# Depthwise products of a transposed-attention kernel: tiles of 64 x 32 instead of 128 x 64 on TensorE, with a reordered start and end

## The chip, the core and the metric

One NeuronCore of a Trainium2 chip runs one program. It has a TensorE (PE, matmuls into PSUM, fed by weight loads, PEld), a VectorE (DVE), a ScalarE (ACT), a GpSimd (POOL) and a SyncE (SP, which here issues nearly all DMAs). The metric is the device time of one execution, in microseconds (us); smaller is better.

## The reference

The input x is (4, 192, 64, 64) in float32: four images of 192 channels. Cut to what matters:

```python
x = x + conv_ref(group_norm(x, 32 groups))          # out = residual + block

def conv_ref(x):                                    # B=4, C=192, L=4096, 8 heads of 24 channels
    xn = layernorm_over_channels(x, ln1_w, ln1_b)
    q = dwconv3x3(conv1x1(xn, wq), dwq)             # the same for k and v
    q = q / max(norm(q over L), 1e-12)              # the same for k
    attn = softmax(einsum('bndl,bnel->bnde', q, k) * scale)      # 24 x 24 a head
    out = einsum('bnde,bnel->bndl', attn, v)
    return layernorm_over_channels(out, ln2_w, ln2_b)
```

The depthwise 3x3 convolution has its own nine taps for each channel. For q and k it is done on TensorE, for v on VectorE.

## The kernel before

**Chunks and steps.** Each image is cut into four chunks of 16 rows (1024 pixels), so there are 16 chunks. A step d (from -3 to 17) treats several chunks at different stages of a pipeline: chunk d+3 is normalised by group and centred, chunk d+2 gets its layernorm factor and its 1x1 convolutions, chunk d its depthwise products, its transposes and its share of the Gram matrix q k^T, and chunk d-4 the second layernorm and the residual. Steps 4, 8, 12 and 16 are softmax steps: the Gram matrix of an image is complete then. Steps 1, 5 and 9 are group-norm steps, in which the statistics of the next image are turned into factors.

**The order on TensorE** is written out by hand, one line of words for each kind of step (`EVEN`, `ODD`, `SOFT`, and `ORDERS` for the first and last). ACT walks the same words and evacuates what PE wrote.

```python
EVEN = "o0 o1 o2 d0 var d1 T0 d2 T1 c0 ovar T2 c1 c2 mean gram c3"
ODD = "gm d0 var d1 gv T0 d2 ovar T1 c0 T2 c1 c2 mean gram c3 c4"
SOFT = "n d0 rk var d1 at T0 d2 o0 T1 o1 c0 T2 o2 c1 mean c2 ovar gram c3"
```

- `c0` to `c2` are 1x1 convolutions for q and k (128 channels each), `c3` and `c4` for v, in `conv` (L1129; the split one, four tiles of 64 x 64, is L1123).
- `d0` to `d2` are the depthwise products of 128 channels of q and k, in `depthwise` (L1144); `T0` to `T2` the transposes of their results, in `turn` (L1158); `gram` the products over pixels (L1170).
- `mean`, `var`, `ovar`, `gm`, `gv` are sums over channels by a matmul with a constant matrix into the one PSUM bank `stat` (L1111, L1104, L1106). Each may start only when the one before it has been read.
- `n`, `rk`, `at` belong to the softmax (L1199, L1204 and L1206, L1213 and L1215), `o0` to `o2` are attention times v (L1187, L1191), for a pair of chunks.

Words `o`, `d`, `T` and `c` write into three PSUM slots of two banks, used in turn: a word may start when the word three places before it has been evacuated (`slot_free`).

**The depthwise products.** ACT writes the convolved rows into padded planes `Yq`, split by row and column parity. SP copies them by DMA into `P3` so that the 128 partitions hold 16 channels times 8 shifts (`replicate`: six copies of a tile as soon as its old content is used, `EARLY`, and two when the next chunk's convolution is there, `LATE`). A stationary operand `wdw` of 128 x 64 holds the taps; its 64 columns are 4 output positions times 16 channels. Each matmul streams 256 columns.

**VectorE** has its own program for each step: sums of squares (`sum_squares`), bn_stats (`statistics`), the first taps of v (`tap_pair`, nine of them a step), `normalise` (after the layernorm factor of ACT), more taps, the second layernorm and the residual of an older chunk (`finish`), and `center`. Group-norm stages and softmax stages stand in between. What `center` writes is squared by ACT (`square`), and this square is what `sum_squares` of the next step adds; PE's `var` needs that sum, ACT's factor needs `var`, `normalise` the factor, and the convolutions `normalise`.

**ScalarE** also takes the sums of squares of q and k (`norm`, four instructions with an accumulator for each word `c`), and applies the group norm (`affine`, after `T1`, as soon as `gn_b` is there).

**GpSimd** adds groups for `mean` and adds squares of the outputs (`sum_out`).

**The end.** After the taps of the last step, DVE, PE and ACT run the last softmax, the outputs of chunks 10 to 15 and their layernorms:

```python
    CH - 2: "d0 d1 T0 d2 T1 T2",
    CH - 1: "d0 gram@14 d1 T0 d2 T1 T2 gram",
    CH: "n o0@10 rk o1@10 at o2@10",
    CH + 1: "o0@12 ovar@10 o1@12 ovar@11 o2@12 o0@14 ovar@12 o1@14 ovar@13 o2@14 ovar@14 ovar@15",
```

Of the kernel before, what the change touches and what calls it, by code (L numbers as in the profile page):

```python
# [24 lines left out]
CG = 16  # L25
NG = 8
# [31 lines left out]
def stats_of(d):  # L58
# [61 lines left out]
def build(nc, x, wq, wk, wv, dwq, dwk, dwv, scale, ln1_w, ln1_b, ln2_w, ln2_b, out):  # L120
    ctx = ExitStack()
    with ctx:
# [13 lines left out]
        wdw = sb("wdw", [128, 24, 2, 64])  # L136
# [52 lines left out]
        dk = osq[0:32, 1, 0:384].rearrange("p (u c) -> p u c", u=12)  # L189
# [33 lines left out]
        o_mm = sem("o_mm"); o_done = sem("o_done"); ow_last = sem("ow_last"); x3_in = [sem(f"x3_in{g}") for g in range(3)]; osum_half = sem("osum_half"); osum_done = sem("osum_done"); ovar_done = sem("ovar_done")  # L223
# [14 lines left out]
        def square_of(q, g):  # L238

            return late_sq[:, (q - LATE_OUT) // 2, g] if q >= LATE_OUT else osq[:, min(g, 1)]  # L240

# [43 lines left out]
        def slot_free(tok):  # L285
# [4 lines left out]
            what, n, c = RING[at]  # L290
            return {"o": (o_done, out_n(c, n)), "d": (devac_done, c * NQ + n + 1),
# [30 lines left out]
        def _(sp):  # L322
# [52 lines left out]
            for d in range(FIRST_STEP, CH):  # L375
                e = d + 1
                for t in range(NQ):
                    if in_range(e):
# [10 lines left out]
                if d < 0:  # L389
                    load_stats(stats_of(d + 1))  # L390
# [20 lines left out]
        def _(pool):  # L411
# [21 lines left out]
                                    pattern=[[-64, 2], [-1, CG]], channel_multiplier=1).then_inc(const_done, 1)  # L433
# [7 lines left out]
            for pos in range(1, 4):  # L441
                nc.gpsimd.affine_select(out=fold[:], in_=fold[:], compare_op=ALU.not_equal, fill=1.0, base=-CG * pos,
                                        pattern=[[-64, 2], [-1, CG]], channel_multiplier=1).then_inc(const_done, 1)
# [43 lines left out]
            sum_out(LATE_OUT)  # L487
            pool.wait_ge(o_done, out_n(CH - 2, 1))
            late = square_of(CH - 2, 0)
            nc.gpsimd.tensor_tensor(late, late, square_of(CH - 2, 1), ALU.add).then_inc(osum_half, 1)  # L490

        @block.scalar
        def _(act):
# [134 lines left out]
            def norm(c, t):  # L628
# [99 lines left out]
        def _(dve):  # L728
# [259 lines left out]
            for d in range(CH):  # L988
# [16 lines left out]
                else:  # L1005
                    if ln:
                        sum_squares(d + 2)
# [276 lines left out]
```

## Time and profile before

| | |
|---|---|
| median of three runs | 668.9 us (667.9 to 669.7) |
| the profiled execution | 668.4 us, of which its span is 666.7 |
| busy: PE, DVE, ACT, POOL | 617.3, 478.6, 433.1, 97.8 us |
| depthwise matmuls in the trace (L1144) | 1536, in 48 units of 32, busy 178.8 us |
| mean granted TensorE clock | 0.97 of full speed |
| DMA | 100.33 MB, mean 150 GB/s |

All durations come from one profiled execution. "Busy" of PE is the time in which a matmul was under way; matmuls overlap, so the pace of a unit is read from the start of a word to the start of the next. The span runs from the first to the last instruction, and the device time has 1.7 us around it.

### The profile page before, as it was taken

How to read it: one execution, taken by the hardware profiler on the slowest of the kernel's cores; microseconds unless marked ns; L12 is line 12 of the kernel's file. 1: busy time of each engine (PE TensorE's matmuls, PEld its weight loads, DVE VectorE, ACT ScalarE, POOL GpSimd, SP SyncE). 2: the span in 40 equal slices, each digit the busy share in tenths (PEclk: the TensorE clock that was granted, in tenths of full speed). 3: DMA queues.
4: the chain of work that ended last, by engine and by line, in shares of the span. 5: the costliest groups of instructions: out<-in, count | busy, mean ns of one | idle time of the engine just before them, and what ended most of it. 6: DMA issues, size and time to landing. Idle time of an engine off the chain costs nothing.

```text
span 666.7 us, 10990 instructions
## 1 busy us (share of the span) xinstructions
PE 617.3 (93%) x4084; PEld 328.5 (49%) x4084; DVE 478.6 (72%) x527; ACT 433.1 (65%) x940; POOL 97.8 (15%) x97
## 2 busy tenths in 40 slices
PE   2897899999999989999999999999999999998962
PEld 1632556555555345455556345455556355675210
DVE  2674488687957669649996669549886569398586
ACT  1446385958584956859594866859494876766661
POOL 3000020302030502122020312022020310000040
PEclk9679899999999999999999999999999999999995
DMA  9427886769648686379858565378538455674175
GB/s 200 68 47 156 172 191 159 148 148 190 151 94 174 133 205 163 85 194 209 212 120 203 103 163 165 87 195 214 141 85 212 94 131 159 168 209 110 28 187 145
DMA packets 86428, 100.33 MB, mean 150 GB/s; under 512 B 13604, under 2 KB 63336, under 8 KB 86376
## 3 DMA queue, kind: packets, MB, share of 16 engines
q1 hardware_dynamic: 85680, 99.19, 63.6%
q8 instruction: 33, 0.54, 0.4%
q10 hardware_dynamic: 696, 0.45, 0.3%
q14 instruction: 19, 0.16, 0.1%
HBM read 35.11 MB, written 12.58 MB: 72 GB/s over the span
## 4 chain that ended last, share of the span: by engine, by line
PE 76%; DVE 10%; ACT 5%; issue 3%; DMA 2%; SPq 2%; POOL 0%; ACTq 0%; DVEq 0%; POOLq 0%
PE slot L1129 23%; PE slot L1144 20%; PE stat L1111 7%; PE slot L1158 6%; PE slot L1187 6%; PE gs L1170 5%; PE slot L1123 3%; PE slot L1191 3%; DMA qkT<-in_L_conv_wv_dram 2%; DVE z L831 1%; SPq L361 1%; DVE vt L831 1%; DVE xs L831 1%; ACT Yq L597 1%; PE slot L1064 1%
## 5 line engine op out<-in xcount | busy, mean ns | idle before, releaser
L1144 PE MATMUL slot<-P,wdw 128*64 128x256 f32 x1536 | 178.8, 387 | 3.0 <-issue 3.0
L1129 PE MATMUL slot<-z,wT 64*128 64x512 f32 x768 | 178.9, 604 | 1.1 <-DVE z L823 0.7
L831 DVE SCALAR_TENSOR_TENSOR vt<-Yv,dw_v,vt 128x1024 f32<-128x1024 f32 x120 | 168.6, 1405 | 1.8
L1144 PEld LDWEIGHTS slot<-P,wdw 128*64 128x64 f32 x1536 | 108.6, 138 | 72.8 <-issue 24.2
L666 ACT ACTIVATE acc<-slot 128x1024 f32<-128x1024 f32 x48 | 49.3, 1026 | 102.2 <-PE slot L1144 102.2
L1129 PEld LDWEIGHTS slot<-z,wT 64*128 64x128 f32 x768 | 70.6, 187 | 84.8 <-issue 82.0
L831 DVE SCALAR_TENSOR_TENSOR vs<-Yv,dw_v,vs 128x1024 f32<-128x1024 f32 x56 | 71.6, 1278 | 10.6 <-ACT Yv L626 10.6
L472 POOL TENSOR_TENSOR gsum<-z 128x512 f32<-128x512 f32 x13 | 27.5, 2112 | 308.2 <-ACT z L531 308.2
L637 ACT ACTIVATE acc<-acc 128x256 f32<-128x256 f32 x168 | 68.0, 426 | 0.0
L597 ACT ACTIVATE Yq<-slot,bias 128x512 f32<-128x512 f32 x96 | 60.8, 693 | 0.0
L1158 PEld LDWEIGHTS slot<-ident,acc 128*128 128x128 f32 x384 | 41.9, 141 | 23.2 <-issue 22.1
L674 ACT ACTIVATE qkT<-slot 128x1024 f32<-128x1024 f32 x48 | 49.0, 1021 | 5.2 <-PE slot L1158 5.2
L1158 PE MATMUL slot<-ident,acc 128*128 128x128 f32 x384 | 52.0, 278 | 0.2
L1170 PEld LDWEIGHTS gs<-qkT 128*96 128x96 f32 x512 | 45.8, 165 | 9.1 <-issue 7.7
L823 DVE TENSOR_TENSOR z<-z,rstd 128x1536 f32<-128x1536 f32 x16 | 28.1, 1756 | 27.4 <-ACT rstd L545 27.4
L1170 PE MATMUL gs<-qkT 128*96 128x96 f32 x512 | 46.3, 248 | 1.1 <-ACT qkT L674 1.1
L1187 PE MATMUL slot<-vt,attn_t 128*64 128x512 f32 x180 | 43.7, 603 | 0.0
L871 DVE TENSOR_TENSOR ow<-ow,rstd 128x1536 f32<-128x1536 f32 x12 | 24.7, 2055 | 20.0 <-ACT rstd L560 20.0
L818 DVE TENSOR_TENSOR z<-z,stat 128x1536 f32<-128x1536 f32 x16 | 28.0, 1751 | 13.8 <-PE stat L1111 13.8
L637 ACT ACTIVATION_READ_ACCUMULATOR acc<-acc 128x1 f32 x168 | 35.5, 211 | 0.0
L801 DVE TENSOR_TENSOR sq<-sq 128x512 f32<-128x512 f32 x16 | 11.0, 690 | 25.5 <-ACT sq L537 25.5
L651 ACT ACTIVATE ow<-slot,vec 128x1024 f32<-128x1024 f32 x18 | 20.1, 1117 | 13.7 <-PE slot L1191 13.6
(176 smaller groups left out, 661.7 us busy)
## 6 DMA issues: line engine op xcount, KB each, us to landing
P<-Yq SPq DMA_DIRECT2D x384, 132.0 KB, 3.2
z<-in_x_dram SPq DMA_DIRECT2D x30, 384.0 KB, 5.7
xr<-in_x_dram SPq DMA_DIRECT2D x26, 384.0 KB, 7.1
xs<-in_x_dram SPq DMA_DIRECT2D x24, 384.0 KB, 5.7
out_dram<-xr SPq DMA_DIRECT2D x24, 384.0 KB, 5.9
qkT<-in_x_dram SPq DMA_DIRECT2D x4, 384.0 KB, 6.5
out_dram<-qkT SPq DMA_DIRECT2D x4, 384.0 KB, 4.2
xr<-in_x_dram SPq DMA_DIRECT2D x6, 128.0 KB, 11.1
```

The source lines that it names most:

```text
L597: last = nc.scalar.activation(planes(t, b, x * (2 * PLANE + QP), [[PLANE + 1, 2], [QP, K2], [1, 32]]), ps[:, :].rearrange("p (a x c y) -> ...
L637: last = nc.scalar.activation(spare, acc[t][:, p], ACT.Square, accum_out=nsq[:, 4 * t + p, c % 4:c % 4 + 1])
L666: nc.scalar.activation(acc[t][:, :, :].rearrange("p a b -> p (a b)"), slot_of(tok)[:, :], ACT.Copy).then_inc(devac_done, 1)
L674: nc.scalar.activation(qkT[:, :, :, 128 * t:128 * t + 128].rearrange("p k q x -> p (k q) x"), slot_of(tok)[:, :].rearrange("p (r x) -> p r ...
L823: nc.vector.tensor_tensor(zb[:, :, :], zb[:, :, :], spread(rstd[:, :]), ALU.mult).then_inc(z_done, 1)
L831: nc.vector.scalar_tensor_tensor(out=o, in0=src, scalar=wcol, in1=o, op0=ALU.mult, op1=ALU.add).then_inc(done if n == ROUNDS else step, 1)
L1111: nc.tensor.matmul(stat[:, :], mean_bd[:, :], src, start=True, stop=True).then_inc(done, 1)
L1129: last = nc.tensor.matmul(dst[:, HN * j:HN * j + HN], wT[half(j), g, 128 * t:128 * t + 128], zb[half(j), g, :], start=(g == 0), stop=(g == ...
L1144: last = nc.tensor.matmul(dst[64 * i:64 * i + 64, PX * p:PX * p + PX], wdw[:, NG * t + g, dd, :], P3[:, t, g, :].rearrange("p (a e) -> p a ...
L1158: last = nc.tensor.transpose(at, acc[t][:, p, 128 * k:128 * k + 128], ident[:, :])
L1170: last = nc.tensor.matmul(gs[0:P, P * h:P * h + P], q, kk, start=(d % 4 == 0 and k == 0 and pos == 0 and h == 0), stop=(d % 4 == 3 and k = ...
L1187: nc.tensor.matmul(dst[half(j), HN * i:HN * i + HN], attn_t[:, b, cols], v_tile[:, HN * j:HN * j + HN], start=True, stop=False, tile_posit ...
```

## The change

A depthwise product is cut into tiles of 64 rows by 32 columns: 64 partitions of `P3` hold 8 channels times 8 shifts, and the 32 columns are 4 positions times 8 channels. Eight tiles (2 halves of the rows by 4 places of the columns) stand in the array at once, each half of the rows writing its own PSUM bank. The number of matmuls doubles, their columns stay 256. `wdw` has half its size, and what is derived from the order of channels follows: the strides of `turn`, `fold`, the places of `nsq`, and the diagonal `dk`, which gets a buffer of its own.

With it come: the group-norm stages 1 to 3 ahead of bn_stats and the first taps; the load of chunk 6's statistics moved behind the first copies into `P3`; a new order of the last two steps (`o0@10` into step 15, `ovar@10` ahead of the use of the attention); the squares of chunks 10 to 15 added by DVE (or by accumulating on PE, `sum_in_two_parts`) instead of POOL; and the last pair's output written bank by bank, so that the squares of chunk 14 are complete one unit earlier.

```diff
-    CH - 1: "d0 gram@14 d1 T0 d2 T1 T2 gram",
-    CH: "n o0@10 rk o1@10 at o2@10",
-    CH + 1: "o0@12 ovar@10 o1@12 ovar@11 o2@12 o0@14 ovar@12 o1@14 ovar@13 o2@14 ovar@14 ovar@15",
+    CH - 1: "d0 gram@14 d1 T0 o0@10 d2 T1 T2 gram",
+    CH: "n o1@10 rk o2@10 at ovar@10",
+    CH + 1: "o0@12 ovar@11 o1@12 o2@12 o0@14 ovar@12 o1@14 ovar@13 o2@14 ovar@14 ovar@15",
...
-        wdw = sb("wdw", [128, 24, 2, 64])
+        wdw = sb("wdw", [128, 24, 2, 32])
...
-        dk = osq[0:32, 1, 0:384].rearrange("p (u c) -> p u c", u=12)
+        dk = sb("dk", [32, 12, 32])
...
+        def last_banks(g):
+
+            return (((0, 0), (0, 1)), ((0, 2), (1, 2)), ((1, 0), (1, 1)))[g]
...
                         replicate(e, t, EARLY if e % 4 < 3 else EARLY + LATE)
+                    if t == NQ - 1 and d == -1:
+                        load_stats(6)
...
-                if d < 0:
+                if d in (-3, -1):
                     load_stats(stats_of(d + 1))
...
-            sum_out(LATE_OUT)
-            pool.wait_ge(o_done, out_n(CH - 2, 1))
-            late = square_of(CH - 2, 0)
-            nc.gpsimd.tensor_tensor(late, late, square_of(CH - 2, 1), ALU.add).then_inc(osum_half, 1)
...
-                    last = nc.scalar.activation(spare, acc[t][:, p], ACT.Square, accum_out=nsq[:, 4 * t + p, c % 4:c % 4 + 1])
+                    last = nc.scalar.activation(spare, acc[t][:, p], ACT.Square, accum_out=nsq[:, 4 * t + 2 * (p % 2) + p // 2, c % 4:c % 4 + 1])
...
+            def last_evacuate(g, ps):
+
+                banks = last_banks(g)
+                for n, (i, gg) in enumerate(banks):
+                    last = nc.scalar.activation(last_square(i, gg), ps[:, HN * n:HN * n + HN], ACT.Square)
+                last.then_inc(o_done, 1)
+                for n, (i, gg) in enumerate(banks):
+                    last = nc.scalar.activation(out_pair(CH - 2)[:, i, gg], ps[:, HN * n:HN * n + HN], ACT.Copy,
+                                                scale=vec[:, gg, 2:3])
+                last.then_inc(o_copied, 1)
...
-                            m = 32 * co + CG * ro
-                            v = taps[:, :, ro, eps:eps + 1].to_broadcast([128, 24, CG])
-                            i = sel16[:, :].rearrange("p (o c) -> p o c", o=1).to_broadcast([128, 24, CG])
-                            last = nc.vector.tensor_tensor(wdw[:, :, dd, m:m + CG], v, i, ALU.mult)
+                            m = CG * co + C8 * ro
+                            for h in range(2):
+                                v = taps[half(h), :, ro, eps:eps + 1].to_broadcast([64, 24, C8])
+                                i = sel16[half(h), C8 * h:C8 * h + C8].rearrange("p (o c) -> p o c", o=1).to_broadcast([64, 24, C8])
+                                last = nc.vector.tensor_tensor(wdw[half(h), :, dd, m:m + C8], v, i, ALU.mult)
...
+            def add_last_squares(i):
+
+                dve.wait_ge(o_done, out_n(CH - 2, 1 + i))
+                first = last_square(i, 0)
+                nc.vector.tensor_tensor(first, first, last_square(i, 1), ALU.add).then_inc(sq_half, 1)
+                dve.wait_ge(sq_half, i + 1)
+                nc.vector.tensor_tensor(first, first, last_square(i, 2), ALU.add).then_inc(osum_done, 1)
...
-                    if b > 0:
-                        dve.wait_ge(osum_done, min(2 * b, 5))
...
-                    nc.vector.tensor_tensor(dk, col, eye, ALU.mult).then_inc(dk_done, 1)
+                    for h in range(2):
...
                     if ln:
                         sum_squares(d + 2)
+                    if gn:
+                        for stage in range(1, 4):
+                            group_norm((d + 3) // 4, stage)
                     if stats_of(d):
                         statistics(stats_of(d))
                     tap_pair(d, 0)
...
-                if gn:
-                    group_norm((d + 3) // 4, 1)
...
-                    if gn:
-                        if n in (1, 2):
-                            group_norm((d + 3) // 4, n + 1)
-                        if n in (4, 5):
-                            group_norm((d + 3) // 4, n)
+                    if gn and n in (2, 4):
+                        group_norm((d + 3) // 4, 3 + n // 2)
...
-            for stage in range(1, 8):
+            for stage in range(1, 6):
                 softmax(B - 1, stage)
-            for g in (1, 2):
-                add_squares(CH - 6, g)
-            for q in range(CH - 6, CH - 3):
-                finish(q)
+            add_squares(CH - 6, 1)
+            for stage in range(6, 8):
+                softmax(B - 1, stage)
+            finish(CH - 6)
+            add_squares(LATE_OUT, 1)
+            scale_output(CH - 5)
+            add_squares(LATE_OUT, 2)
+            add_residual(CH - 5)
+            finish(CH - 4)
             scale_output(CH - 3)
-            add_squares(CH - 2, 2)
+            add_last_squares(0)
             add_residual(CH - 3)
-            dve.wait_ge(ow_last, 1)
+            add_last_squares(1)
             finish(CH - 2)
             finish_by_groups(CH - 1)
...
+            def sum_in_two_parts(tok):
...
+                nc.tensor.matmul(stat[:, :], mean_bd[:, :], square_of(CH - 6, 0)[:, cols], start=True, stop=False)
+                nc.tensor.matmul(stat[:, :], mean_bd[:, :], square_of(CH - 6, 2)[:, cols], start=False, stop=True).then_inc(ovar_done, 1)
...
-                for p in range(4):
+                for r in range(2):
                     for dd in range(2):
-                        for i in range(2):
-                            g = 2 * p + i
-                            last = nc.tensor.matmul(dst[64 * i:64 * i + 64, PX * p:PX * p + PX], wdw[:, NG * t + g, dd, :],
-                                                    P3[:, t, g, :].rearrange("p (a e) -> p a e", e=QP)[:, :, dd:dd + 32],
-                                                    start=(dd == 0), stop=(dd == 1), tile_position=(0, 64 * i))
+                        for k in range(4):
+                            for h in range(2):
+                                g, at = 4 * r + k, HN * h + PX * r
+                                last = nc.tensor.matmul(dst[32 * k:32 * k + 32, at:at + PX], wdw[half(h), NG * t + g, dd, :],
+                                                        P3[half(h), t, g, :].rearrange("p (a e) -> p a e", e=QP)[:, :, dd:dd + 32],
+                                                        start=(dd == 0), stop=(dd == 1), tile_position=(64 * h, 32 * k),
+                                                        skip_group_check=True)
...
-                    for p in range(4):
-                        at = dst[:, HN * k:HN * k + HN].rearrange("p (q g c) -> p g q c", q=4, c=CG)[:, 2 * p:2 * p + 2]
-                        last = nc.tensor.transpose(at, acc[t][:, p, 128 * k:128 * k + 128], ident[:, :])
+                    for h in range(2):
+                        for r in range(2):
+                            at = dst[:, HN * k:HN * k + HN].rearrange("p (q r g h c) -> p r h g q c", q=4, r=2, g=4, h=2)[:, r, h]
+                            last = nc.tensor.transpose(at, acc[t][:, 2 * h + r, 128 * k:128 * k + 128], ident[:, :])
```

## Rows read from the trace of the kernel before

**Rows 1.** The page, busy time of each engine in the span

```profile
PE 617.3 (93%) x4084; PEld 328.5 (49%) x4084; DVE 478.6 (72%) x527; ACT 433.1 (65%) x940; POOL 97.8 (15%) x97
```

**Rows 2.** Stretches: from:to length, busy (instructions) by engine, PEclk, DMA share, GB/s

```profile
102.75:195.11 92.36, 92.18 (x642) 52.50 (x640) 76.26 (x72) 65.68 (x153) 15.42 (x7) 1.00 0.72 157
351.90:501.31 149.41, 148.01 (x995) 77.81 (x993) 110.51 (x116) 106.89 (x233) 27.73 (x13) 1.00 0.59 151
247.82:254.10 6.28, 6.28 (x35) 3.03 (x35) 5.79 (x8) 1.32 (x2) 0.00 (x0) 0.73 0.88 220
...
398.83:403.60 4.77, 4.77 (x35) 2.58 (x36) 4.72 (x7) 1.34 (x3) 0.00 (x0) 1.00 0.83 248
```

**Rows 3.** PE in order of time, steps 5 and 9: start, length, what, [idle before]

```profile
247.82 1.54 PE L1111 MATMUL stat<-sq,mean_bd 128*128 128x512 f32 x2 [3.17 <-DVE gm L778]
...
398.83 1.10 PE L1111 MATMUL stat<-sq,mean_bd 128*128 128x512 f32 x2 [1.40 <-DVE gm L778]
```

**Rows 4.** The chain that ended last, from 578 us: start, length, what

```profile
578.01 1.28 DVE vs L831
...
611.05 0.23 PE gs L1199 x2
```

**Rows 5.** PE in order of time, steps 4, 6 and 8

```profile
202.72 0.56 PE L1204 MATMUL gs<-osq,ones 32*96 32x192 f32 x2
...
287.96 3.67 PE L1144 MATMUL slot<-P,wdw 128*64 128x256 f32 x32
...
346.23 2.85 PE L1129 MATMUL slot<-z,wT 64*128 64x512 f32 x12
349.00 2.81 PE L1123 MATMUL slot<-z,wT 64*64 64x512 f32 x24
...
351.90 3.67 PE L1144 MATMUL slot<-P,wdw 128*64 128x256 f32 x32
355.51 0.56 PE L1204 MATMUL gs<-osq,ones 32*96 32x192 f32 x2
...
366.86 1.89 PE L1187 MATMUL slot<-vt,attn_t 128*64 128x512 f32 x8
```

**Rows 6.** PE in order of time, two runs of short matmuls

```profile
20.37 0.69 PE L1070 MATMUL gs<-ident,acc 4*64 4x4 f32 x12
...
387.86 2.88 PE L1170 MATMUL gs<-qkT 128*96 128x96 f32 x32
```

**Rows 7.** DVE in order of time, step 0

```profile
79.04 1.88 DVE L767 BATCH_NORM_STATS2 bn<-xs 128x6 f32<-128x512 f32 x3 [8.81 <-DMA xs<-in_x_dram]
...
98.47 1.75 DVE L818 TENSOR_TENSOR z<-z,stat 128x1536 f32<-128x1536 f32 x1 [2.59 <-PE stat L1111]
```

**Rows 8.** SP's DMA queue in order of time, ahead of step 0

```profile
55.02 16.42 SPq L361 DMA_DIRECT2D P<-Yq  x24
```

**Rows 9.** ACT in order of time, end of step 7

```profile
349.12 0.26 ACT L608 ACTIVATE Yv<-Yv 128x64 f32<-128x64 f32 x1 [0.20 <-PE slot L1129]
...
349.48 1.11 ACT L612 ACTIVATE Yv<-slot,bias 128x1024 f32<-128x1024 f32 x1
351.88 0.26 ACT L619 ACTIVATE Yv<-zrow 64x64 f32<-64x64 f32 x1 [1.29 <-PE slot L1123]
```

**Rows 10.** DVE in order of time, steps 6 to 8 and 13

```profile
294.11 1.76 DVE L823 TENSOR_TENSOR z<-z,rstd 128x1536 f32<-128x1536 f32 x1 [8.34 <-ACT rstd L545]
...
317.59 0.69 DVE L801 TENSOR_TENSOR sq<-sq 128x512 f32<-128x512 f32 x1 [1.55 <-ACT sq L537]
...
345.67 1.74 DVE L818 TENSOR_TENSOR z<-z,stat 128x1536 f32<-128x1536 f32 x1
...
359.42 0.45 DVE L945 TENSOR_SCALAR smw<-sm,rden 96x96 f32<-96x96 f32 x2
...
545.46 0.69 DVE L803 TENSOR_TENSOR sq<-sq 128x512 f32<-128x512 f32 x1
```

More of the change, by code:

```diff
@@ L25 @@
 CG = 16
+C8 = 8
 NG = 8
@@ L222, in build @@
         xr_late = [sem(f"xr_late{i}") for i in range(4)];
-        o_mm = sem("o_mm"); o_done = sem("o_done"); ow_last = sem("ow_last"); x3_in = [sem(f"x3_in{g}") for g in range(3)]; osum_half = sem("osum_half"); osum_done = sem("osum_done"); ovar_done = sem("ovar_done")
+        o_mm = sem("o_mm"); o_done = sem("o_done"); o_copied = sem("o_copied"); sq_half = sem("sq_half"); x3_in = [sem(f"x3_in{g}") for g in range(3)]; osum_half = sem("osum_half"); osum_done = sem("osum_done"); ovar_done = sem("ovar_done")
         ln2_step = sem("ln2_step"); r2_done = sem("r2_done"); fin_done = sem("fin_done")
@@ L290, in slot_free @@
             what, n, c = RING[at]
+            if what == "o" and c == CH - 6 and n == 2:
+                return o_copied, 1
+            if what == "o" and c == LATE_OUT and n == 2:
+                return o_copied, 2
             return {"o": (o_done, out_n(c, n)), "d": (devac_done, c * NQ + n + 1),
@@ L441, in _ @@
             for pos in range(1, 4):
-                nc.gpsimd.affine_select(out=fold[:], in_=fold[:], compare_op=ALU.not_equal, fill=1.0, base=-CG * pos,
-                                        pattern=[[-64, 2], [-1, CG]], channel_multiplier=1).then_inc(const_done, 1)
+                nc.gpsimd.affine_select(out=fold[:], in_=fold[:], compare_op=ALU.not_equal, fill=1.0, base=-C8 * pos,
+                                        pattern=[[-32, 4], [-1, C8]], channel_multiplier=1).then_inc(const_done, 1)
                 pool.wait_ge(const_done, 2 + pos)
@@ L645, in out_evacuate @@
                     act.wait_ge(fin_done, q)
-                if q == CH - 2 and g == 2:
+                if q == CH - 2:
+                    last_evacuate(g, ps)
+                    return
+                if g == 2 and q >= CH - 6:
+                    if q < LATE_OUT:
+                        act.wait_ge(osum_half, q // 2 + 1)
                     nc.scalar.activation(square_of(q, g), ps[:, :], ACT.Square).then_inc(o_done, 1)
                     nc.scalar.activation(out_pair(q)[:, :, g], ps[:, :].rearrange("p (i n) -> p i n", i=2), ACT.Copy,
-                                         scale=vec[:, g, 2:3]).then_inc(ow_last, 1)
+                                         scale=vec[:, g, 2:3]).then_inc(o_copied, 1)
                     return
@@ L865, in tap_pair, with copied @@
                     split_tap(*split_taps(d)[at])
+            def copied(q):
+                if q < CH - 6:
+                    dve.wait_ge(o_done, out_n(q - q % 2, 2))
+                else:
+                    dve.wait_ge(o_copied, {10: 1, 11: 1, 12: 2, 13: 2, 14: 4, 15: 5}[q])
             def scale_output(q):
@@ L1111, in channel_sum @@
                 nc.tensor.matmul(stat[:, :], mean_bd[:, :], src, start=True, stop=True).then_inc(done, 1)
+            def sum_in_two_parts(tok):
+                c = tok[2]
+                free = stat_free(tok)
+                pe.wait_ge(free[0], free[1])
+                pe.wait_ge(osum_half, c // 2 + 1)
+                pe.wait_ge(o_done, out_n(CH - 6, 2))
+                cols = slice(HN * (c % 2), HN * (c % 2) + HN)
+                nc.tensor.matmul(stat[:, :], mean_bd[:, :], square_of(CH - 6, 0)[:, cols], start=True, stop=False)
+                nc.tensor.matmul(stat[:, :], mean_bd[:, :], square_of(CH - 6, 2)[:, cols], start=False, stop=True).then_inc(ovar_done, 1)
             def conv(tok):
@@ L1183, in output @@
                 dst, v_split = slot_of(tok), vs_of(q // 2)
+                if q == CH - 2:
+                    last_output(g, dst, v_split, b)
+                    return
                 for i in range(2):
@@ L1194, in output, with last_output @@
                 last.then_inc(o_mm, 1)
+            def last_output(g, dst, v_split, b):
+                for n, (i, gg) in enumerate(last_banks(g)):
+                    cols = slice(64 * gg, 64 * gg + 64)
+                    for j in range(2):
+                        nc.tensor.matmul(dst[half(j), HN * n:HN * n + HN], attn_t[:, b, cols],
+                                         vt_of(CH - 2 + i)[:, HN * j:HN * j + HN],
+                                         start=True, stop=False, tile_position=(0, 64 * j), skip_group_check=True)
+                for n, (i, gg) in enumerate(last_banks(g)):
+                    cols = slice(64 * gg, 64 * gg + 64)
+                    for j in range(2):
+                        last = nc.tensor.matmul(dst[half(j), HN * n:HN * n + HN], attn_s[half(i), b, cols],
+                                                v_split[half(i), HN * j:HN * j + HN], start=False, stop=True,
+                                                tile_position=(64 * i, 64 * j), skip_group_check=True)
+                last.then_inc(o_mm, 1)
             def norms(b):
```

21 lines of the change are left out of this document (15 added, 6 removed).

## The prediction

> **What bounds the kernel now.** I read the busy line of the page, then busy time by stretch, then PE's order of time around the depthwise units, then DVE, ACT and SP where PE waits or will wait. PE is busy 617.3 of 666.7 us, DVE 478.6, ACT 433.1 [rows 1]. In the four steps 8 to 11 PE is busy 148.0 of 149.4 us, DVE 110.5, ACT 106.9 [rows 2]: there PE sets the time and the others have some 40 us of air, but spread over a chain, not free at one place. Two kinds of place differ. In the steps after a softmax step (5 and 9), `var` waits 3.17 and 1.40 us for DVE's group-norm line, because `stat` is not free before it [rows 3]; after the longer wait the same 35 matmuls took 6.28 us at a granted clock of 0.73 instead of 4.77 at 1.00 [rows 2]. And from 578.01 on the chain is DVE's taps, which run to the matmul `n` at 611.05 [rows 4]: the six depthwise units of steps 14 and 15 lie under it. Behind `n` 55.6 us of tail follow, in which PE, ACT and DVE take turns.
>
> **The unit itself.** A depthwise unit is one `d` of the order: 32 matmuls in the trace (each of the 16 in the code stands twice), 351.90 to 355.51, so 3.6 us, or 16 pairs of 0.225 [rows 5]. After, it is 64 smaller ones, eight tiles at once: 8 waves. Does a wave of eight cost what a wave of two costs? The nearest rows: a conv of 12 matmuls, two tiles at once, takes 2.85 us, the split conv of 24, four at once, 2.81, both over 512 columns [rows 5]: twice the tiles cost nothing. So I take 8 x 0.225 = 1.8, with 0.1 for the change of tile shape that 16 waves carried once as well: 1.9, saving 1.7. Bounds: 1.8 below; above, no saving (eight at once, and four across the columns, are shown nowhere), or more than now if pairs of load and matmul cannot follow fast enough. Twelve of them start in 0.69 us minus their length of 0.22, 43 ns each; 32 of 96 columns need 2.88 us, 90 ns each [rows 6]. The new unit wants 28 ns. I take 1.9, since starts of one wave already lie almost on each other (24 in six waves).
>
> The Trainium skill has a rule against this, in "TensorE: Matmul & The Clock Gate", section Part 2, "Decode and dispatch": with hardware decode off the sequencer spends about 62 ns on a matmul. By that the unit would be 64 x 62 = 4.0 us, an estimate, 0.4 longer than now, and the kernel about 673. The 43 ns row leans against it, though it is only 12 matmuls long.
>
> **Where the saving meets the other engines.** 42 units lie before 578.01; all of their 1.7 would be 72. I walk the stretches.
>
> Start: DVE's first step waits 8.81 for `xs` until 79.04, works without a gap, then waits 2.59 for `mean` [rows 7]. SP now issues 24 copies in a row from 55.02 for 16.42 us and this load behind them [rows 8]; the change takes the wait for chunk 6's load out from ahead of the copies. That is worth 0 to 8.81; I take 3.2. The 2.59 goes, as PE is three units ahead. Gain 5.8.
>
> Steps 1 to 3: 102.75 to 195.11 is 92.4 us with DVE busy 76.3 [rows 2]. Between steps DVE must wait for ACT's square of its own result, about 1.55 each, so the floor is 81 and the gain 0 to 11.4. I take 8: in the group-norm step ACT's squares stand behind `affine` and the norms. Then to `rk` of step 4 at 202.72 [rows 5]: now 7.6. DVE's sums, ACT's evacuation of c3 (349.12 to 349.48 + 1.11, so 1.5), that of c4 and the factors until `rk` (351.88 to 355.51, 3.6, of which 0.6 was the wait for d0's end, and +0.3 because `dk` is two instructions now) are left: 4.8 [rows 5, 9]. Gain 2.8.
>
> Softmax steps (4, 8, 12), `rk` to the first `o`: 355.51 to 366.86, 11.35, with two units [rows 5]. DVE writes `smw` until 359.87 [rows 10], PE asks for it at 360.9; when d1 is 1.7 shorter PE waits 0.7, and `normalise` ahead of the last stages costs 0.2 more. Gain 2.5 each, 7.5. From there to the step's end nothing of the change lies on PE.
>
> Steps 5 and 9: three units, 5.2 each, and the group-norm stage now runs ahead of bn_stats and the first taps, so the 3.17 with its slower clock (1.5) shrinks. But `var` still waits for sum_squares, and `gn_b` is computed behind two more rounds of taps, about 15 to 17 us into the step as before, while PE reaches T1 5 us sooner: ACT stands before `affine`, c0's evacuation behind it, and c2 waits for the slot. I take 5.6 and 4.2; bounds 0 and 9.9, 0 and 6.6.
>
> Steps 6, 7 to `rk` of 8: now 287.96 to 355.51, 67.55 [rows 5]. DVE reaches `normalise` 6.15 after d0's start (294.11), after the change 4.4. Then it has no gap but ACT's square until sum_squares, 23.5 later (317.59), and none to the end of `center`, 29.8 later (345.67 + 1.74) [rows 10]. Then square 1.55 and 4.8 as above: 64.1. Gain 3.5, of 10.3 that PE would give. Steps 10, 11 are the same without one bn_stats on this path (1.88 [rows 7]): 5.3. Together 8.8.
>
> Step 13: two units in full, the first 0.3, since sum_squares ends at 546.15 [rows 10] and d0 would end before. 3.8. Steps 14, 15: 0, under the taps.
>
> Sum ahead of `n`: 5.8 + 8 + 2.8 + 7.5 + 9.8 + 8.8 + 3.8 = 46.5.
>
> Clock: in each softmax step PE now idles some 4.7 us between d0 and `rk`; the row of step 5 prices such a wait at 6.28 - 4.77 = 1.5. Three times: +4.5. Before `n` PE idles likewise: +1.5.
>
> Tail: squares are added on DVE, `ovar@10` comes before attention is used, the last output goes by banks so that chunk 14's sum is ready one unit sooner. DVE's six finishes and seven sums are about 29 us behind attention; ACT's evacuations and six factors about 22, interleaved with it. Bounds 0 and 10; I take 3.5 of the 55.6. The setup's 16 short products instead of 8 lie before the first unit under PE's convolutions; uncovered they cost under 1. The softmax's own `dk` buffer drops a wait on a sum long done: 0. `ident`, `fold`, the order of `nsq` and the strides of T keep counts and sizes: 0, or if strides cost T, ACT waits instead of PE.
>
> The profiled execution has 668.4 us (span 666.7 and 1.7 around it), the median of the runs is 668.9. 668.4 - 46.5 + 6.0 - 3.5 = 624.4; I say **625**. DVE, through `center`, square, sum_squares, is then the bound of most steps.
>
> **Rivals.**
> (a) PE remains the bound: DVE's and ACT's waits fold up and the units count in full: 668.4 - 72 - 3.5 = 593. For it: DVE has 39 us of air in 149 [rows 2]. Against: in steps 6 and 7 its list has no gap [rows 10].
> (b) Pairs follow at the 43 ns of [rows 6]: unit 2.85, saving 0.75. The places where DVE bounds lose less; about 33 instead of 46.5, and half the slow clock: 634. For it: no stretch shows 28 ns.
> (c) Eight tiles do not run at once (four column tiles share a path): unit 3.6 as now, the change does not do what it says. Left are the start (3), the 3.17 + 1.5 of step 5, 1.4 of step 9, the tail 3.5: 656. Against: four at once already do.
> (d) Slower: PE's sequencer needs longer for a pair than the array. Place: the second half of each unit, when what stood ready is used up. At the 90 ns of [rows 6] a unit is 5.8, +2.2 x 42 = 92 on (c): 748. It decides from 61 ns a pair, where 42 x 0.29 eats (c)'s 12 us. Against: 43 ns was reached, and those 90 are what 96 columns cost.
>
> **Chances.** Forecast 0.62 (612 to 638 by the bounds of steps 1 to 3, the group-norm steps and the start), (a) 0.12, (b) 0.13, (c) 0.08, (d) 0.05. The range takes the forecast, (b) and the upper part of (a): 601 to 648. About 0.3% can be told from no change. Faster 0.93; within 0.3% 0.02, where (d) sits near its point; slower 0.05.
>
> **What would show it.** Units of 64 matmuls at 1.8 to 2.0 us: the first step holds; 2.8 is (b), 3.6 (c). PE busy near 540, DVE near 478 and its share up to three quarters. PE waiting ahead of `rk` 4 to 5 us and ahead of `var` in steps 7 and 11 about 2, for DVE and ACT; granted clock below 1 there. No 3.17 in step 5. Taps of steps 14 and 15 still 33 us on the chain. I am wrong if PE's waits stay small (then (a)), or if copies of `P` land late and d0 waits for DMA.

## The result, and the profile after

The changed kernel takes 626.8 us (median; 626.3 to 628.1), the kernel before 668.6 on the same chip: a ratio of 0.938 (95% interval 0.936 to 0.940). Predicted were 625. The profiled execution has 626.3 us and a span of 624.5. Its busy line, beside that of before [rows 1]:

```profile
PE 548.8 (88%) x5624; PEld 279.6 (45%) x5624; DVE 488.2 (78%) x543; ACT 429.8 (69%) x946; POOL 94.8 (15%) x94
```

PE's busy time fell by 68.5 us and the span by 42.2. What follows is PE in order of time: the softmax steps 4, 8 and 12, the waits of steps 5 and 7, and the end. They answer to [rows 3] and [rows 5].

```profile
186.08 0.56 PE L1283 MATMUL gs<-dk,ones 32*96 32x192 f32 x2 [2.31 <-DVE dk L964]
...
188.34 3.13 PE L1203 MATMUL slot<-P,wdw 64*32 64x256 f32 x64
...
234.32 1.23 PE L1158 MATMUL stat<-osq,mean_bd 128*128 128x512 f32 x2 [2.31 <-DVE gm L817]
...
295.38 1.12 PE L1158 MATMUL stat<-sq,mean_bd 128*128 128x512 f32 x2 [3.11 <-DVE sq L830]
296.44 3.60 PE L1203 MATMUL slot<-P,wdw 64*32 64x256 f32 x64
...
317.17 2.08 PE L1158 MATMUL stat<-gsum,mean_bd 128*128 128x512 f32 x2 [3.15 <-POOL gsum L488]
319.04 3.56 PE L1231 MATMUL gs<-qkT 128*96 128x96 f32 x32
...
328.21 1.96 PE L1203 MATMUL slot<-P,wdw 64*32 64x256 f32 x64
...
331.25 0.56 PE L1283 MATMUL gs<-dk,ones 32*96 32x192 f32 x2 [1.08 <-DVE dk L964]
...
333.06 1.96 PE L1203 MATMUL slot<-P,wdw 64*32 64x256 f32 x64
...
338.11 1.98 PE L1203 MATMUL slot<-P,wdw 64*32 64x256 f32 x64
340.01 1.94 PE L1251 MATMUL slot<-vt,attn_t 128*64 128x512 f32 x8
...
468.75 0.56 PE L1283 MATMUL gs<-dk,ones 32*96 32x192 f32 x2 [1.08 <-DVE dk L964]
...
470.56 3.64 PE L1203 MATMUL slot<-P,wdw 64*32 64x256 f32 x64
...
569.62 0.28 PE L1278 MATMUL gs<-ns,fold 128*32 128x12 f32 x2 [3.98 <-DVE ns L955]
569.83 3.52 PE L1251 MATMUL slot<-vt,attn_t 128*64 128x512 f32 x8
```

A unit is now 64 records in 1.90 us (338.11 to 340.01) instead of 32 in 3.6. Behind a wait of PE the same unit can take 3.13 to 3.64, and `n` is followed by an `o` of 3.52: TensorE is granted one of two clocks, 1.2 or 2.4 GHz, and there it had the lower one for most of the time. Two units, at the upper clock and behind the wait of 3.11 (from:to length, busy of PE, PEld, DVE, ACT, POOL, then PEclk, the granted share of full clock, DMA share, GB/s):

```profile
338.20:340.00 1.80, 1.80 (x64) 1.04 (x64) 1.73 (x6) 1.03 (x1) 0.00 (x0) 1.00 1.09 341
296.44:299.90 3.46, 3.46 (x65) 1.77 (x64) 3.46 (x5) 1.32 (x2) 0.00 (x0) 0.52 1.04 296
```

A short wait need not cost the clock: behind the 1.08 ahead of `rk` the next unit took 1.96 in step 8 (333.06) and 3.64 in step 12 (470.56). In step 7 PE waits 3.11 for DVE's squares and 3.15 for a sum of POOL's.

Then two stretches, `c4`'s end to `n` and `n` to the end (columns as above). After:

```profile
533.79:569.62 35.83, 26.46 (x517) 18.52 (x513) 32.94 (x30) 25.83 (x68) 0.00 (x0) 1.00 0.68 179
569.62:624.50 54.88, 39.02 (x164) 11.22 (x164) 34.75 (x52) 25.68 (x40) 0.00 (x0) 0.81 0.49 119
```

Before:

```profile
575.22:611.05 35.83, 33.67 (x308) 24.06 (x304) 32.93 (x30) 24.59 (x66) 0.00 (x0) 1.00 0.60 162
611.05:666.70 55.65, 36.35 (x176) 10.13 (x176) 36.76 (x47) 27.08 (x36) 7.96 (x3) 0.86 0.52 128
```

The stretch under the taps has the same length to the hundredth, with 7.2 us less of PE in it. The whole, stretch by stretch, from starts in PE's order of time (the forecast without its clock term of 4.5 for the softmax waits):

| stretch | before | after | gain | forecast |
|---|---|---|---|---|
| to the first unit of step 1 | 104.17 | 96.22 | 8.0 | 5.8 |
| from there to `rk` of step 4 | 98.55 | 89.86 | 8.7 | 10.8 |
| `rk` to the first `o`, steps 4, 8, 12 | 3 x 11.35 | 9.64, 8.76, 9.70 | 6.0 | 7.5 |
| first `o` to the end of steps 4, 8 | 2 x 26.9 | 28.07, 28.64 | -2.9 | 0 |
| step 5, first unit to first `o` | 38.33 | 32.50 | 5.8 | 5.6 |
| step 9, the same | 34.95 | 28.52 | 6.4 | 4.2 |
| step 6's first unit to `rk` of 8 | 67.55 | 66.30 | 1.3 | 3.5 |
| step 10's first unit to `rk` of 12 | 67.54 | 62.92 | 4.6 | 5.3 |
| step 13 to `c4`'s end | 32.37 | 28.70 | 3.7 | 3.8 |
| `c4`'s end to `n` | 35.83 | 35.83 | 0 | 0 |
| `n` to the end | 55.65 | 54.88 | 0.8 | 2.0 |

### The profile page after: what moved, and what is told of

Read it like the earlier page. It is cut to its first block, busy times and chain, and to the rows that moved or that the text cites. A ratio compares the mean times of both kernels' runs of the same rounds, so it can differ in the third digit from the quotient of the medians.

```text
span 624.5 us, 14083 instructions
## 1 busy us (share of the span) xinstructions
PE 548.8 (88%) x5624; PEld 279.6 (45%) x5624; DVE 488.2 (78%) x543; ACT 429.8 (69%) x946; POOL 94.8 (15%) x94
## 4 chain that ended last, share of the span: by engine, by line
PE 40%; DVE 38%; ACT 10%; issue 5%; DMA 3%; POOL 2%; SPq 1%; DVEq 0%; ACTq 0%
PE slot L1187 13%; DVE vt L858 12%; DVE vs L858 7%; PE slot L1251 5%; PE stat L1158 5%; PE slot L1203 3%; PE slot L1219 3%; PE slot L1255 3%; PE gs L1231 2%; DVE z L850 2%; PE slot L1181 2%; DVE bn L794 2%; DVE xr L913 2%; DMA z<-in_x_dram 2%; DVE z L845 2%
## 5 line engine op out<-in xcount | busy, mean ns | idle before, releaser
L1187 PE MATMUL slot<-z,wT 64*128 64x512 f32 x768 | 181.5, 611 | 4.7 <-DVE z L850 2.6
L858 DVE SCALAR_TENSOR_TENSOR vt<-Yv,dw_v,vt 128x1024 f32<-128x1024 f32 x120 | 171.9, 1432 | 1.9
L1203 PE MATMUL slot<-P,wdw 64*32 64x256 f32 x3072 | 99.0, 396 | 2.0 <-DMA P<-Yq 2.0
L858 DVE SCALAR_TENSOR_TENSOR vs<-Yv,dw_v,vs 128x1024 f32<-128x1024 f32 x56 | 78.7, 1406 | 6.5 <-ACT Yv L636 6.5
L1203 PEld LDWEIGHTS slot<-P,wdw 64*32 64x32 f32 x3072 | 57.3, 110 | 42.6 <-issue 24.6
L486 POOL TENSOR_TENSOR gsum<-z 128x512 f32<-128x512 f32 x13 | 31.0, 2381 | 280.6 <-ACT z L541 280.6
L547 ACT ACTIVATE sq<-z 128x1536 f32<-128x1536 f32 x16 | 23.7, 1481 | 36.6 <-DVE z L845 36.6
L1251 PE MATMUL slot<-vt,attn_t 128*64 128x512 f32 x168 | 42.3, 625 | 0.0
L905 DVE TENSOR_TENSOR ow<-ow,rstd 128x1536 f32<-128x1536 f32 x12 | 21.0, 1753 | 14.5 <-ACT rstd L570 14.5
L1158 PE MATMUL stat<-sq,mean_bd 128*128 128x512 f32 x32 | 20.6, 730 | 12.3 <-DVE sq L830 9.4
```

What stands on the lines that cost most here:

```text
L858: nc.vector.scalar_tensor_tensor(out=o, in0=src, scalar=wcol, in1=o, op0=ALU.mult, op1=ALU.add).then_inc(done if n == ROUNDS else step, 1)
L1158: nc.tensor.matmul(stat[:, :], mean_bd[:, :], src, start=True, stop=True).then_inc(done, 1)
L1187: last = nc.tensor.matmul(dst[:, HN * j:HN * j + HN], wT[half(j), g, 128 * t:128 * t + 128], zb[half(j), g, :], start=(g == 0), stop=(g == ...
L1203: last = nc.tensor.matmul(dst[32 * k:32 * k + 32, at:at + PX], wdw[half(h), NG * t + g, dd, :], P3[half(h), t, g, :].rearrange("p (a e) -> ...
L1251: nc.tensor.matmul(dst[half(j), HN * i:HN * i + HN], attn_t[:, b, cols], v_tile[:, HN * j:HN * j + HN], start=True, stop=False, tile_posit ...
```

## Experiments

My theory: the units are really 1.9 us; PE bound the kernel before and no longer does, so that DVE's order of work and the waits that it hands on set most steps. Rivals: PE still bounds and less of it would still pay; PE's issue is near its floor and eats the rest; or the other edits (start, group norm, end) made the gain.

**Which part made the gain.** `e1_old_tiles` is the changed kernel with the old tiles, `e2_tiles_only` the kernel before with the new ones (the same edit the other way round). The core of it, against the changed kernel:

```diff
-                for r in range(2):
+                for p in range(4):
...
-                        for k in range(4):
-                            for h in range(2):
+                        for i in range(2):
...
-                                                        start=(dd == 0), stop=(dd == 1), tile_position=(64 * h, 32 * k),
+                                                    start=(dd == 0), stop=(dd == 1), tile_position=(0, 64 * i))
```

> The changed kernel with the depthwise tiles of before (128 x 64, units of 32 matmuls); all its other edits stay. Theory (the tiles carry the gain, the other edits are worth the waits of steps 5 and 9, 3 us at the start and a little at the end): 656, units of 3.6 us, PE bound again. Rival (the reordered start, group norm and end carry most of it): 645 or less. Rival (they are worth nothing): 668.

> The kernel before with the new tiles alone (and the layout that follows from them). Theory: units of 1.9, but the group-norm stage again behind bn_stats and the first taps, so the waits of var in steps 5 and 9 are back, and the old start and end: 634 to 642. Rival (the two halves add up with nothing between them): 669 minus what the first kernel of this call lacks. Rival (the tiles gain only with the other edits): 655 or more.

Old tiles: 658.8 us (ratio to before 0.986, 0.982 to 0.990). New tiles alone: 644.9 (0.965, 0.962 to 0.969), slower than I expected. The other edits alone are worth 10, the tiles alone 24, both together 42: 8 us, give or take 4 by the intervals, come only from having both. PE's stat matmuls with `sq` in the kernel with tiles only (line, engine, what, count, busy, mean ns, idle before it and what ended that):

```profile
L1116 PE MATMUL stat<-sq,mean_bd 128*128 128x512 f32 x28 | 17.8, 720 | 21.2 <-DVE gm L780 10.3 <-DVE sq L805 8.9 <-ACT Yq L598 2.0
```

10.3 us are waits for the group-norm line, in steps 1, 5 and 9. Before, that was 3.17 and 1.40 in steps 5 and 9 [rows 3]; a faster PE runs into it harder, and the group-norm stage ahead of bn_stats takes most of it away: 0.86 is left at this place, in step 1, and 2.31 and 0.15 at the next stat matmul of steps 5 and 9 (`ovar`). In the kernel with the old tiles PE waits only 2.0 us between 60 and 575 us.

**Is the unit near a floor of issue?** `e10_half_columns` splits each matmul in two of half the columns: the same products, twice the pairs.

```diff
+                    for part in range(2):
...
-                                g, at = 4 * r + k, HN * h + PX * r
+                                    g, at = 4 * r + k, HN * h + PX * r + PX // 2 * part
```

> Each depthwise matmul of the changed kernel is split into two of half the columns (128 matmuls of 128 columns a unit, the same array work). Theory (the array bounds a wave and pairs can follow faster than 28 ns): units of 1.9 to 2.1, time within 5 us of the change's 627. Rival (PE's sequencer needs about 28 ns a pair or more, and the unit of 1.9 is already at that floor): units of 3.6 or more, time 650 or more.

663.4 us (0.991, 0.988 to 0.994): nearly all of the gain is gone. PE in order of time, and the wait by its total, number and longest:

```profile
240.23 2.03 PE L1205 MATMUL slot<-P,wdw 64*32 64x128 f32 x128
244.47 0.65 PE L1205 MATMUL slot<-P,wdw 64*32 64x128 f32 x29
247.42 2.69 PE L1205 MATMUL slot<-P,wdw 64*32 64x128 f32 x99 [2.30 <-issue]
```

```profile
PE slot L1205 <- issue: 50.1, 26, 4.9
```

A unit whose instructions stand ready takes 2.03 for 128 records, 16 ns each, so the pace of pairs is no limit. But in 26 places PE has nothing to start, up to 4.9 us long. That is what rival (d) named, "when what stood ready is used up", but in lumps and not as a pace. The DMA queue that brings instructions moved 45 packets in the changed kernel and 69 here (packets, MB, share):

```profile
q8 instruction: 45, 0.74, 0.5%
```

```profile
q8 instruction: 69, 1.13, 0.8%
```

The 24 packets more, of 16384 bytes each, are 64 bytes for each of the 6144 records of matmuls and weight loads that came with the split. And the trace says what PE waited for: these packets come 9.6 us apart in the mean, and each of the 26 waits ends 1.22 to 1.65 us after one has landed (landed 209.25, next record 210.53; 245.99 and 247.42; 326.79 and 328.29). So it was the next block of instructions, and not a slow decode of what was there. Why a block came late stays open: during the wait from 206.97 to 210.53 the DMA engines were busy 0.42 of the time, during that from 323.75 to 328.29 throughout. The changed kernel itself has no such wait at its units; the fastest version below has two, of 1.71 and 0.68, which end 1.43 and 1.58 behind such a packet.

"TensorE: Matmul & The Clock Gate" of the Trainium skill, Part 2, "Decode and dispatch", has about 62 ns for a matmul with hardware decode off. Counted by records that gave 4.0 us a unit; counted by matmuls of the code, which stand twice in the trace, it gives 2.0, and the changed kernel alone could not exclude it. The 128 records in 2.03 are 64 of the code at 32 ns, so here it does not bind. (The prediction held its row of 43 ns against this rule; those 12 records are 6 matmuls of the code, 86 ns each, and said nothing against it.)

**Who bounds.** `e4_light_taps` and `e5_light_taps_before` make three of the nine taps of the large tile of `v` (`vt`) one row high in steps 0 to 13, in the kernel after and before. `e3_half_products` leaves out half of the depthwise products of q and k, so that a unit is 32 records.

```diff
-                tap(Yv[0][:, d % 2, dh:dh + R, dw:dw + W], vt_of(d).rearrange("p (r w) -> p r w", w=W),
+                rows = 1 if d < CH - 2 and 5 <= n <= 7 else R
+                tap(Yv[0][:, d % 2, dh:dh + rows, dw:dw + W], vt_of(d).rearrange("p (r w) -> p r w", w=W)[:, 0:rows],
...
-                    for dd in range(2):
+                    for dd in range(1):
```

> The changed kernel with less work on DVE: in steps 0 to 13 three of the nine taps of the full v tile do one row of sixteen (about 1.1 us less each, 47 us of DVE in all); PE's work is the same. Theory (DVE's chain sets most steps): 603 to 615. Rival (PE sets the time): within 3 us of 627.

> The same cut of the taps in the kernel before. Theory (there PE sets the time in steps 0 to 13): only the waits of var in steps 5 and 9 can fall, 661 to 666. Rival (DVE held the kernel before as well): 650 or less.

> Leaves out half of the depthwise products (the second of the two shifts, dd = 1): units of 32 matmuls in 4 waves, about 1.0 us instead of 1.9. Theory (DVE's chain sets most steps): of the further 42 x 0.9 = 38 us only the places where PE leads count, 6 to 13 us: 614 to 621. Rival (PE still sets the time): 589.

Less DVE: 609.0 us in the changed kernel (0.911, 0.908 to 0.913), 17.8 less than it; 668.5 in the kernel before (1.000, 0.998 to 1.001), nothing. Busy lines, after then before:

```profile
PE 545.1 (90%) x5624; PEld 278.5 (46%) x5624; DVE 439.9 (72%) x543; ACT 430.0 (71%) x946; POOL 84.6 (14%) x94
```

```profile
PE 618.3 (93%) x4084; PEld 328.1 (49%) x4084; DVE 432.0 (65%) x527; ACT 432.3 (65%) x940; POOL 84.8 (13%) x97
```

The same 47 to 48 us of DVE's work were free before and are worth 37% now. So the bound did move; and as it is not 100%, DVE is not alone. Nor is the 17.8 all DVE's own: shorter taps also let POOL's adds end sooner, and between 60 and 575 us PE's waits for the squares fell from 8.9 to 1.4, those for POOL's sum from 4.5 to 0.3.

Less PE: 630.2 us (0.943, 0.942 to 0.945), 3 us *slower* than the changed kernel, where I expected 614 to 621. Step 9 shows how: PE in order of time with half the products, then in the changed kernel.

```profile
377.81 1.10 PE L1158 MATMUL stat<-osq,mean_bd 128*128 128x512 f32 x2 [2.27 <-DVE gm L817]
378.75 1.60 PE L1219 MATMUL slot<-ident,acc 128*128 128x128 f32 x8
380.28 3.92 PE L1187 MATMUL slot<-z,wT 64*128 64x512 f32 x12
```

```profile
376.83 1.10 PE L1158 MATMUL stat<-osq,mean_bd 128*128 128x512 f32 x2 [0.15 <-DVE gm L817]
377.77 1.04 PE L1219 MATMUL slot<-ident,acc 128*128 128x128 f32 x8
378.74 2.85 PE L1187 MATMUL slot<-z,wT 64*128 64x512 f32 x12
```

A wait of 2.27 in place of 0.15, and behind it the same 20 matmuls take 5.52 instead of 3.89. PE did not arrive earlier anywhere that counts, and lost clock: 0.913 over the span against 0.951. 48 units that are 0.95 shorter would take 45 us from PE; its busy time fell by 23.2.

**Where the waits go.** The long waits of steps 7 and 11 are `var` for DVE's squares and `mean` for POOL's sum. `e6_center_first` brings the centering forward in all steps; `e7_sums_inside` also puts the next chunk's squares ahead of the residual; `e8_mean_on_pe` lets PE sum the three groups of `g` itself for 13 chunks (four more 128x512 records each), without POOL; `e9_both` is `e7` and `e8` together. The edits, in this order:

```diff
-                if soft and in_range(d + 3):
+                if in_range(d + 3):
                     center(d + 3)
...
+                if early_sums(d):
+                    scale_output(d - 4)
+                    sum_squares(d + 3)
+                    add_residual(d - 4)
...
-                if in_range(d + 3) and d >= 0:
-                    sum_g(d + 3)
...
+                            for g in range(G3):
+                                last = nc.tensor.matmul(stat[:, :], mean_bd[:, :], z[:, c % 3, g], start=(g == 0), stop=(g == 2))
```

> The changed kernel with center ahead of finish also in the steps without a softmax: no work is added or taken, the square that ACT makes of it runs beside finish. Theory: the way from center over square and sum_squares to var is what bounds, and it gets up to 3.8 us shorter in steps 6, 7, 10 and 11: 615 to 622. Rival (DVE's busy time as a whole or PE sets the time): within 3 us of 627.

> As the kernel with center first, and the next step's sum_squares stands between the two halves of finish, so that it is ready some 2 us sooner. Theory: 1 to 4 us less than with center first alone, 612 to 620. Rival (order on DVE does not matter): within 3 us of 627.

> The changed kernel with the sum over the three groups for mean made by three accumulating matmuls on PE from chunk 3 on, instead of two adds on POOL and one matmul: PE has about 1.7 us more in each of 13 steps (22 us), POOL loses its adds, and DVE's taps beside them (2.2 us instead of 1.3) get shorter. Theory (DVE sets most steps, PE has room): 612 to 622. Rival (PE sets the time): 640 to 649.

> The sums for mean on PE together with center first and sum_squares inside finish. Theory: both shorten the same chain and partly add up: 600 to 612. Rival (PE sets the time): 640 or more.

All four missed: 625.7 (ratio to before 0.937, 0.935 to 0.939), 626.2 (0.937, 0.935 to 0.939), 626.8 (0.939, 0.934 to 0.943) and 626.2 (0.937, 0.933 to 0.940). With the centering first, PE in order of time:

```profile
293.19 1.13 PE L1156 MATMUL stat<-sq,mean_bd 128*128 128x512 f32 x2 [1.45 <-DVE sq L830]
...
314.97 2.08 PE L1156 MATMUL stat<-gsum,mean_bd 128*128 128x512 f32 x2 [4.78 <-POOL gsum L488]
```

`var` waits 1.66 less, `mean` 1.63 more: the wait went to POOL (with the squares early too, `var` has none and `mean` 3.92). Why POOL is late, the order of time of POOL and of DVE's taps shows, in the changed kernel, step 7:

```profile
307.93 6.98 POOL L486 TENSOR_TENSOR gsum<-z 128x512 f32<-128x512 f32 x1 [27.21 <-ACT z L541]
314.99 2.13 POOL L488 TENSOR_TENSOR gsum<-gsum,z 128x512 f32<-128x512 f32 x1
```

```profile
310.12 1.27 DVE L858 SCALAR_TENSOR_TENSOR vt<-Yv,dw_v,vt 128x1024 f32<-128x1024 f32 x1
311.31 1.27 DVE L858 SCALAR_TENSOR_TENSOR vs<-Yv,dw_v,vs 128x1024 f32<-128x1024 f32 x1
312.51 5.69 DVE L858 SCALAR_TENSOR_TENSOR vt<-Yv,dw_v,vt 128x1024 f32<-128x1024 f32 x3
```

The add has its input at 307.93 and ends at 314.91 (the next add starts 0.08 later), 2.40 after DVE's alternation of `vs` and `vt` ends at 312.51; an add of this size takes about 2.1. So it seems to have stood while the taps ran at their normal 1.27, and to have gone when three taps on one tile followed each other, which then took 5.69 together. In the run with the centering first and in the kernel before (POOL, then DVE, of each):

```profile
304.10 8.61 POOL L486 TENSOR_TENSOR gsum<-z 128x512 f32<-128x512 f32 x1 [23.93 <-ACT z L541]
```

```profile
310.32 5.68 DVE L858 SCALAR_TENSOR_TENSOR vt<-Yv,dw_v,vt 128x1024 f32<-128x1024 f32 x3
```

```profile
336.44 2.17 POOL L472 TENSOR_TENSOR gsum<-z 128x512 f32<-128x512 f32 x1 [26.98 <-ACT z L531]
```

```profile
336.20 5.70 DVE L831 SCALAR_TENSOR_TENSOR vt<-Yv,dw_v,vt 128x1024 f32<-128x1024 f32 x3
```

There it ends 2.39 and 2.41 after the three taps begin: an input that came 1.6 us earlier against the taps (6.2 ahead of them instead of 4.6) only gave a longer add. Before, the input came just as the three taps began, and nobody waited. Step 11 and the run with the early squares show the same (2.39 to 2.41 in eight adds of four kernels, the one before among them). Step 2 does not: there, in the changed kernel, the add of 165.16 went at once and took 1.52, beside two alternating taps of 2.29 each. What lets an add in is not shown. "SBUF — State Buffer" of the Trainium skill, section "Who interferes with whom", says that a DVE instruction with two SBUF inputs contends with a GpSimd instruction that reads SBUF. The rows agree, with one difference: by the exclusive lock of that section the loser should stand until the first one finishes, and this add took as long as several taps.

With the sums on PE this contention is gone; taps on DVE in the changed kernel and in that run (count, busy us, mean ns, idle before):

```profile
L858 DVE SCALAR_TENSOR_TENSOR vt<-Yv,dw_v,vt 128x1024 f32<-128x1024 f32 x120 | 171.9, 1432 | 1.9
```

```profile
L856 DVE SCALAR_TENSOR_TENSOR vt<-Yv,dw_v,vt 128x1024 f32<-128x1024 f32 x120 | 155.4, 1295 | 1.9
```

With those of `vs` (78.7 and 71.5) the taps are 23.7 us shorter, by leaving out 26 adds of POOL's. PE's idle time between 60 and 575 us fell from 40.1 to 25.1, yet its busy time in the whole span rose from 548.8 to 565.1: what the waits gave back went into PE's own new work, and 11 of the 13 sums stand where PE had not waited for POOL.

**A version that gains.** If that is right, only chunks 10 and 14 should go to PE. `e11_two_means` does this on top of the centering first, `e12_two_means_sums` on top of the early squares.

```diff
+                        if c not in (10, 14):
+                            pe.wait_ge(gsum_done, pool_sums(c) + 1)
                             channel_sum(tok, gsum, mean_done)
+                        else:
+                            pe.wait_ge(g_done, c + 1)
...
+                            for g in range(G3):
```

> The kernel after with the centering brought forward in every step, and with TensorE summing the three groups of g itself for the two chunks alone (10 and 14, in steps 7 and 11) whose mean still waited for GpSimd's sum, 4.78 and 3.01 us there in the run with the centering first. TensorE pays two more 128x512 matmuls for each of the two, about 1.1 us each. Theory (the wait moved from VectorE's squares to GpSimd's sum, and the run with all thirteen means on TensorE gave its gain back as TensorE's own work): 7.8 us of waits go, 2 to 3 us of work come, so 620 to 622.5. Rival (whatever wait is taken away, VectorE's taps are late by as much further on): 624.5 to 626.5, with the waits found again at a later instruction.

> The same with the squares of the next chunk also put ahead of the residual of the output in the even steps without softmax, so that neither the var nor the mean of chunks 10 and 14 waits. With those squares alone put early the two var waits were gone and the two mean waits were 3.92 and 4.35 us. Theory: 8.3 us of waits go, 2 to 3 us of work come: 619.5 to 622. Rival (VectorE is late by as much further on): 624.5 to 626.5.

619.0 us (614.7 to 620.6; ratio to before 0.924, 0.920 to 0.929) and 615.7 (613.6 to 618.8; 0.921, 0.918 to 0.924). The intervals lie below that of the change (0.936 to 0.940); between these two runs the difference is not settled. Both are below the 620 to 622.5 and 619.5 to 622 expected: the theory was right in direction and too small in size, and where the rest came from is not shown. The cleanest pair is the last run and `e9_both`, which differ only in the other 11 sums: on PE 626.2, left to POOL 615.7. PE and then DVE in step 7 with the two means on PE:

```profile
305.17 5.42 PE L1191 MATMUL slot<-z,wT 64*128 64x512 f32 x24
310.52 2.84 PE L1325 MATMUL stat<-z,mean_bd 128*128 128x512 f32 x6
313.20 2.88 PE L1235 MATMUL gs<-qkT 128*96 128x96 f32 x32
...
324.73 0.56 PE L1287 MATMUL gs<-dk,ones 32*96 32x192 f32 x2 [1.09 <-DVE dk L970]
```

```profile
310.67 3.92 DVE L864 SCALAR_TENSOR_TENSOR vt<-Yv,dw_v,vt 128x1024 f32<-128x1024 f32 x3
```

No wait for `mean`, the gram at 2.88 instead of 3.56, the three taps at 3.92 instead of 5.69, and `rk` of step 8 at 324.73 instead of 331.25.

## Why the prediction was right, and where its steps missed

The total came out 2 us from the forecast, but the stretches miss it by up to 2.9 us, some up and some down: that it is so near is in part luck. Step by step:

- *The unit.* Forecast 1.9, measured 1.90; rivals (b) and (c) fall. That "twice the tiles cost nothing" carried over from four tiles to eight.
- *The start and steps 1 to 3* came to 16.6 together, as forecast, by two errors that cancel: the start gave 8.0 instead of 5.8, the rest 8.7 instead of 10.8. The wait for `xs` fell only from 8.81 [rows 7] to 6.55, 2.3 instead of my 3.2; with the 2.59 for `mean`, which did go, that makes 4.9 of the 8.0, and I cannot put the other 3.1 to one row.
- *Softmax steps.* 1.7, 2.6 and 1.7 instead of 2.5 each. In two of them the unit between `rk` and the softmax ran at the lower clock (3.13 and 3.64). The waits ahead of `rk`, which I put at 4.7, are 2.31, 1.08 and 1.08: PE had already waited elsewhere.
- *Missed: "From there to the step's end nothing of the change lies on PE."* There PE waits 1.07 in step 4 and 1.64 in step 8 for DVE's centering, and steps 4 and 8 lose 2.9.
- *Steps 5 and 9.* 5.8 and 6.4 for 5.6 and 4.2, but not by the path forecast. That was ACT behind `affine`, with PE waiting for a slot at c2: PE has no such wait in these two steps (in step 1 it has, 1.78). The 3.17 is gone; in its place 2.31 stands at `ovar` in step 5, for DVE's line on `gm` that must read `stat` first and stands behind taps and `normalise`, and 1.5 of slow clock behind it. So the near number of step 5 is luck. Step 9 has only 0.15 there and nearly reached its bound of 6.6.
- *Missed: steps 6 and 7.* 1.3 instead of 3.5. I followed DVE's list alone; POOL's add, late beside the taps, was in no step of mine; and the clock's losses behind the two waits of 3.1 (3.60 for a unit, 2.08 and 3.56 for `mean` and gram), though `var`'s stands among my signs, were in no term of the sum. The stretch also holds seven units, so PE alone would give 11.9 and not the 10.3 that I wrote. Steps 10 and 11 have the first wait in full and 1.39 of the second, and gave 4.6 of 5.3.
- *Step 13* 3.7 for 3.8; *steps 14 and 15* 0, as worked out.
- *Clock.* 6.0 forecast for four waits. Those ahead of `rk` in steps 4 and 12 and of `n` show it and cost about 1.6, 1.7 and 1.6 (lengths beside those at the upper clock), that in step 8 nothing: 4.9. But steps 5, 7 and 11 lose about 1.5, 3.3 and 1.6 more in the same way (clock 0.69 from 235.34 to 240.60, 0.63 from 436.24 to 440.81). All together is some 11, nearly twice the term, and half of it at places that the term did not have.
- *Tail.* Mis-sized: 0.8 instead of the 2.0 (3.5 less 1.5 for the clock). DVE's busy time fell by 2.0 there and PE's rose by 2.7 at a clock of 0.81 instead of 0.86.
- *The bound.* "DVE is then the bound of most steps" is half right: light taps gain 17.8 of 48, and half the products gain nothing, but POOL's sum and the squares behind ACT take their turn.
- *Signs.* PE busy 549 for "near 540", `var` in steps 7 and 11 waiting 3.1 for "about 2", DVE 488 and 78% for 478 and three quarters: POOL's adds, which now fall more often beside taps, are in that difference (`vs` 78.7 us after, 71.6 before). Copies of `P` that land late ahead of a `d`, one of my signs of being wrong, show twice in step 15 (1.16 and 0.82), under the taps, where they cost nothing.

Rival (a), 593 us, is excluded by the 626.8 and by half the products; rival (d) by the units themselves, though with twice the pairs PE does run dry, for want of instructions and not by a pace.

## What to carry to other kernels

When a change takes work from the bounding engine, walk the stretches and ask at each place what is late next, on every engine, a slow helper too: here 48 units that are 1.7 shorter, 82 us, gave 24 alone and 32 on top of the other edits. Before moving work onto the engine that has just been relieved, move only the instances that are waited for: 13 sums gained nothing, two of them 7 to 11 us together with DVE's order. And work can be left out on an engine without any gain, or with a loss, if the engine then waits and returns at a lower clock: here half of the depthwise products, 23 us of PE's busy time, for a kernel 3 us slower.

## What the runs showed of the hardware

- One POOL add of 128x512 beside alternating DVE taps took 1.52 us (step 2 of the changed kernel) and 8.61 (step 7 with the centering first). Without 26 such adds the taps were 23.7 us shorter, about 0.9 an add.
- TensorE with twice the pairs had 26 lumps without an instruction to start, 50.1 us, each ended 1.2 to 1.7 us after a packet of instructions had landed, though a unit with its instructions ready ran at 16 ns a record.
- Behind waits of 2.3 to 4.0 us, groups of 1.9 took 2.9 to 3.6 at a granted clock of 0.52 to 0.63; behind waits of 1.08 a unit took 1.96 once and 3.64 once.
